# Six fillers fewer ahead of the first key products, and earlier scores in the last two attentions of a two-layer decoder

## The diff under test

The first block of fillers has 6 instead of 12, and the 2 fillers ahead of the first turn of stage e go. In stage d TensorE makes scores 2 and 3 right after scores 0 and 1, ahead of the second keys and the values; on ScalarE the value copies and the second masked queries move from step 1 to step 3, behind that step's exponentials; its copies stand ahead of the exponentials of a step, with a lag of 3; VectorE's second key terms move from step 1 to 2, and GpSimd adds them behind its first division. In stage e scores 2 and 3 go ahead of the queries 2 and 3, whose banks change.

```diff
-        LAG_D, LAG_E = 2, 3
+        LAG_D, LAG_E = 3, 3
...
-        KEEP_BUSY_A = (12, 1, 8)
+        KEEP_BUSY_A = (6, 1, 8)
         KEEP_BUSY = (5, 4, 5, 11)
-        KEEP_BUSY_E = (2,)
+        KEEP_BUSY_E = ()
...
-        E_SCORES, E_MIXED = (3, 4, 5, 1), 2
+        E_QUERIES, E_SCORES, E_MIXED = (2, 0), (3, 4, 5, 1), 2
...
                 scores(0)
+                scores(2)
                 keys(1)
                 values(0)
                 values(1)
-                scores(2)
...
-                    ps = claim(1 + i % 2, (qc_done, i + 1))
+                    ps = claim(E_QUERIES[i % 2], (qc_done, i + 1))
...
                 scores(0)
+                scores(2)
                 queries(2)
                 queries(3)
-                scores(2)
...
                 for k in range(AH // 2 + LAG_D):
+                    m = k - LAG_D
+                    if m >= 0 and m % 2:
+                        act.wait_ge(d_pt, m + 1)
+                        if m >= 4:
+                            act.wait_ge(d_av, m - 3)
+                        copy(ptd[:, m % 4, :], bank[6 + m % 2][:]).then_inc(d_eva, 1)
                     if k < AH // 2:
                         act.wait_ge(d_max, k + 1)
...
-                    if k == 1:
+                    if k == 3:
 
                         act.wait_ge(d_v_ps, 1)
                         act.wait_ge(d_zero, 1)
...
                         masked_queries(1)
-                    m = k - LAG_D
-                    if m >= 0 and m % 2:
-                        act.wait_ge(d_pt, m + 1)
-                        if m >= 4:
-                            act.wait_ge(d_av, m - 3)
-                        copy(ptd[:, m % 4, :], bank[6 + m % 2][:]).then_inc(d_eva, 1)
...
-                    copy(qc[:, 2 * i:2 * i + 2, :], bank[1 + i % 2][:, 0:2 * P].rearrange("p (a n) -> p a n", a=2)).then_inc(qc_done, 1)
+                    copy(qc[:, 2 * i:2 * i + 2, :], bank[E_QUERIES[i % 2]][:, 0:2 * P].rearrange("p (a n) -> p a n", a=2)).then_inc(qc_done, 1)
...
-                    if k == 1:
+                    if k == 2:
                         key_terms(1)
...
-            pool.wait_ge(d_rope, 4)
-            pool.tensor_tensor(kt[:, 1, :], kt[:, 1, :], k_sin[:, 1, :], ALU.add).then_inc(d_kt, 1)
             for m in range(AH // 2):
+                if m == 1:
+                    pool.wait_ge(d_rope, 4)
+                    pool.tensor_tensor(kt[:, 1, :], kt[:, 1, :], k_sin[:, 1, :], ALU.add).then_inc(d_kt, 1)
                 divide(m, d_rec, d_norm, pd, sum_d, (1,))
```

## The computation

```python
x = _layernorm(x + _L0_attn_ref(x, ...))      # stage a: linear attention
x = _layernorm(x + _L0_xattn_ref(ctx, x, ..)) # stage b: two graph attention layers
x = _layernorm(x + _L0_ffn_ref(x, ...))       # stage c: ternary gated ffn
x = _layernorm(x + _L1_attn_ref(x, ...))      # stage d: below
x = _layernorm(x + _L1_xattn_ref(x, ctx, ..)) # stage e: cross attention, 16 heads
x = _layernorm(x + _L1_ffn_ref(x, ...))       # stage f: mixture of 8 experts

# stage d, 16 heads of 16, causal
q, k, v = (proj(Wq), proj(Wk), proj(Wv))
q = q * cos + rotate_half(q) * sin
k = k * cos + rotate_half(k) * sin
scores = jnp.einsum('bhqd,bhkd->bhqk', q, k) / math.sqrt(HD)
attn = jax.nn.softmax(jnp.where(causal, -jnp.inf, scores), axis=-1)
out = jnp.einsum('bhqk,bhkd->bhqd', attn, v)
```

## Baseline

| | us |
|---|---|
| time, median of 3 runs (174.18 to 175.03) | 174.2 |
| time of the profiled execution | 174.23 |
| its span, slowest core (cores 171.0 to 172.4) | 172.4 |
| PE busy | 158.3 (92%) |
| DVE busy | 99.8 (58%) |
| ACT busy | 87.0 (50%) |
| POOL busy | 46.2 (27%) |
| fillers, all stages, 75 of them | 25.2 |

### One profiled run, no edit

The page is one execution under the profiler, slowest core; times in us unless marked ns, Lnnn a source line. Parts: engine busy times, 40 slices in busy tenths (PEclk is TensorE's granted clock), DMA queues, the critical chain, the costliest instruction groups (busy, mean ns, idle before and its releaser), DMA issues.

```text
span 172.4 us, 2998 instructions; the slowest of 8 cores (171.0 to 172.4 us)
## 1 busy us (share of the span) xinstructions
PE 158.3 (92%) x1035; PEld 119.3 (69%) x1035; DVE 99.8 (58%) x315; ACT 87.0 (50%) x243; POOL 46.2 (27%) x66
## 2 busy tenths in 40 slices
PE   6999999999999999899879989899987989999990
PEld 5886898886899687778657767657754565465660
DVE  1046489977899967465645698541697334421213
ACT  2032879892799868166521777612785301422220
POOL 2400125639634504950111233210242101000001
PEclk9998999999999999999999999999999999999997
DMA  5999899999606402007999000191000000000000
GB/s 163 200 321 258 190 214 389 350 216 386 228 6 207 162 0 96 3 0 184 311 265 316 25 0 4 36 278 55 0 2 0 0 4 0 0 0 0 0 0 30
DMA packets 5683, 21.11 MB, mean 122 GB/s; under 512 B 1253, under 2 KB 2277, under 8 KB 5093
## 3 DMA queue, kind: packets, MB, share of 16 engines
q1 hardware_dynamic: 5669, 20.93, 41.8%
HBM read 20.80 MB, written 0.13 MB: 121 GB/s over the span
## 4 chain that ended last, share of the span: by engine, by line
PE 52%; issue 20%; DVE 16%; ACT 9%; POOL 2%; POOLq 0%; DVEq 0%; ACTq 0%
PE bank L347 7%; PE bank L352 7%; PE bank L632 4%; PE bank L555 3%; DVE nl L1238 3%; PE bank L811 2%; PE bank L562 2%; PE bank L678 2%; ACT pb L1104 2%; PE bank L700 2%; ACT pb L1006 2%; PE bank L516 2%; PE bank L821 2%; PE bank L727 2%; DVE nmax_e L1401 2%
## 5 line engine op out<-in xcount | busy, mean ns | idle before, releaser
L352 PE MATMUL bank<-warm 128*128 128x512 f32 x75 | 25.2, 457 | 1.4 <-DVE warm L1192 1.4
L1469 POOL TENSOR_TENSOR rstd<-mean_var,minus_half 128x1 f32<-128x1 f32 x9 | 5.2, 581 | 67.8 <-DVE mean_var L1176 67.8
L347 PE MATMUL bank<-ident_block,pb 128*128 128x128 f32 x128 | 19.9, 278 | 3.2 <-POOL pb L1475 1.4
L347 PEld LDWEIGHTS bank<-ident_block,pb 128*128 128x128 f32 x128 | 14.7, 142 | 8.4 <-issue 3.1
L352 PEld LDWEIGHTS bank<-warm 128*128 128x128 f32 x75 | 14.8, 211 | 5.7 <-DVE warm L1192 1.4
L1475 POOL TENSOR_SCALAR pb<-pb,sum_b 128x256 f32<-128x256 f32 x16 | 13.3, 830 | 16.2 <-DVE sum_b L1160 16.2
L1006 ACT ACTIVATE pb<-nl,nmax_b 128x256 f32<-128x256 f32 x32 | 16.0, 505 | 2.3 <-DVE nmax_b L1238 2.1
L1238 DVE CUSTOM_DVE_ANT_0 nl<-nl,ft_mask 128x256 f32<-128x256 f32 x32 | 14.3, 486 | 0.3
L1442 DVE SCALAR_TENSOR_TENSOR ptb<-bank,combine,ptb 128x256 f32<-128x256 f32 x8 | 3.9, 484 | 14.0 <-ACT ptb L1127 14.0
L1060 ACT ACTIVATE pb<-fold_qr,nmin_d 128x256 f32<-128x256 f32 x16 | 8.0, 497 | 6.1 <-DVE nmin_d L1365 6.1
L896 ACT ACTIVATE ptb<-bank 128x512 f32<-128x512 f32 (+1 forms) x18 | 8.9, 495 | 2.4 <-PE bank L347 2.4
(11 more groups left out here) (194 smaller groups left out, 349.5 us busy)
## 6 DMA issues: line engine op xcount, KB each, us to landing
raw<-ffn_dram SPq DMA_DIRECT2D x3, 768.0 KB, 20.3
fold_o<-moe_dram SPq DMA_DIRECT2D x3, 768.0 KB, 8.6
raw<-moe_dram SPq DMA_DIRECT2D x3, 768.0 KB, 9.7
fold_q<-m_q_dram SPq DMA_DIRECT2D x1, 2048.0 KB, 28.5
fold_o<-m_o_dram SPq DMA_DIRECT2D x1, 2048.0 KB, 27.0
fold_kcq<-m_kcq_dram SPq DMA_DIRECT2D x1, 1536.0 KB, 18.9
fold_q<-moe_dram SPq DMA_DIRECT2D x2, 768.0 KB, 7.4
fold_kcq<-wd_qkv_dram SPq DMA_DIRECT2D x1, 1280.0 KB, 7.1
```

The source lines that it names most:

```text
L347: return pe.transpose(dst, src, ident[:])
L352: pe.matmul(b[:], warm[:, 0:P], warm[:], start=True, stop=True)
```

## Forecast, written ahead of the run

The prediction took TensorE to bound the start and summed 174.2 us before, minus 1.4 at the start, plus 0.4 in stage d, nothing for stage e, to 173.2 us, with a range of 171.6 to 174.9.

## Timing with the edit

Run time went up by 3.5%.

The kernel takes 180.32 us (180.11 to 180.51, 4 runs) against 174.19 us before on the same chip: a ratio of 1.0347, interval 1.0322 to 1.0372. It is slower by 6.1 us. On the two chips that the experiments got, many cores ran at a granted TensorE clock near 0.83, with the kernel before nearly all of them (191.6 us there), so spans and stages of experiments are read from cores at 0.99 or more wherever there are such.

What follows compares the result with a forecast made beforehand.

Steps and rivals of the forecast that it cites:

- some 2 us: Stage d: TensorE's forecast wait ahead of scores 4, as the second masked queries would end near 102 us.
- VectorE's minimum of step 4 near 103: Stage d: VectorE would begin this minimum near 103 us, where it began at 102.0 before.
- what the earlier steps had won: Stage d: the minimum of step 2 would start some 2.5 us sooner, with earlier steps already done by step 4.
- 0.4 us: Stage d: net forecast, the stage 0.4 us longer, as later scores 4 give back the earlier start.
- 1.4 us expected: Start: with six fillers fewer, the key block would end near 7.2 us instead of 8.6, a gain of 1.4 us.
- the landing near 4.3 us: Start: key weights issued at 1.16 us would land 3.1 us later, letting keys start about 2.5 us sooner.
- the 6.6 us: Start: moment when TensorE's clock was assumed to rise as before; five of eight keys would take twice 0.22 us.
- The way to 175.6 us: Start, slower case: clock rises only after keys and values, both taking 3.46 us; with stage d's 0.4, 175.6 us; slower: 0.20.
- nothing expected: Stage e: two fillers, 0.5 us at most, against ScalarE's wait for the later queries; counted as nothing.
- ScalarE's wait for the later queries: Stage e: ScalarE would now wait for the later queries; no size given, set against fillers of 0.5 us at most.

## Looking back

### Why the prediction was wrong

The forecast was 173.2 us, with a range of 171.6 to 174.9; the kernel took 180.3 us, against 174.2 before.

**The main cause.** The change puts ScalarE's second masked queries behind the exponentials of step 3, and TensorE needs them for scores 4. It stands idle for 3.59 us in stage d, on every core, and its granted clock falls from 1.00 to 0.50. On the slowest core it is still there at 114 us, more than 11 us after the wait. Stage d takes 32.7 to 35.4 us instead of 28.5. On the slowest core its 6.9 us more, less 0.6 won in stage e, are the loss. With the masked queries put back at step 1 alone, the wait is 0.36 us, the clock stays at 1.00 and the stage takes 26.9 us.

**Stage d: the wait was seen, its price was not.** The forecast had the masked queries end near 102 us and scores 4 wait for them some 2 us; they ended at 102.13, but the wait was 3.59. Some 2 us is the way from 99.80, where scores 4 began before, to 102; with scores 2 moved ahead, TensorE was done with the first turn (the transposes of step 0) at 98.64. The forecast then charged only the delay of scores 4, with VectorE's minimum of step 4 near 103 (it began at 104.31), less what the earlier steps had won, and came to 0.4 us. That is the step that failed: stage d was 6.9 us longer on the slowest core. With 13 fillers in the wait, and scores 4 as late as in the change, the clock stayed at 1.00 and the stage took 29.7 us, so 1.2 of the 6.9 are the late scores, less what the earlier steps won, and 5.7 are the clock. The forecast did think of the clock, but only for the start, where TensorE had been idle; it did not ask what an idle stretch of several us does in the middle.

In this trace 3.59 us of idle time are followed by a clock of 0.50, on every core; where only 0.61 us stayed idle behind the fillers, it kept 1.00. The Trainium skill, "TensorE: Matmul & The Clock Gate", section "What's actually happening", has: "the default state is throttled, and activity releases the throttle". The Trainium skill, in the section "Loop structure matters more than you think" of "TensorE: Matmul & The Clock Gate", has a long DMA wait between matmuls as what lets TensorE go cold. This trace agrees with both, with a single wait, and one for ScalarE instead of a DMA.

**The start: 1.4 us expected, nothing found.** The keys were to start near 4.3 us, run at the lower clock until 6.6 and end near 7.2. On the slowest core their weights landed at 4.97 us and they started at 5.11; all eight then ran at the lower level, 0.47 us each, and ended at 8.86 us, 0.24 later than on the slowest core before. Two steps failed: the landing near 4.3 us, which was that of one core, and the clock, which was to rise at the same moment with half the fillers. No row gives the 6.6 us. With twelve fillers the keys started at 5.61 to 6.73 us by core, and all of them but one product on one core ran at the upper level. With six, four cores started them at 4.3 to 4.7 us, close to the forecast, and the other four at 5.0 to 5.3, behind 0.6 to 1.0 us of idle time; the median length of a key product was 379 ns in all eight cores before, and 568 to 635 ns after. Twelve fillers waste time at the lower level, but the keys that replace them run there too.

Stage c, up to which the two kernels differ in these fillers alone, ended at 85.8 us in the mean of the cores before and at 86.0 after, and on the last core to reach it at 86.50 and 87.15. So on these cores the clock rose later with fewer fillers. In later runs with six fillers, on cores whose clock was near 0.83, the keys had a median of 379 ns on 9 of 12 cores, and stage c ended 1.0 us sooner in the mean than on such cores with twelve; so the gain seems to hang on when the clock rises. What makes it rise sooner or later was not tried. The way to 175.6 us that the forecast named (its sum gives 175.5), a clock that rises only after keys and values, was near the truth on the slowest core for the keys; the values already took 1.87 us against 1.73 before.

**Stage e: nothing expected, 0.6 us found.** It went from 27.48 to 26.87 us. Two fillers, 0.57 us from their start to the products behind them, are gone, and ScalarE's wait for the later queries, which was to offset them, was 0.21 us. Scores 2 and 3 also moved ahead, and no run separates the two.

**The rest of the change is a gain.** With the masked queries early, the cores at full clock spanned 168.0 to 171.3 us in two profiles and their timed runs, against 171.0 to 172.4 before; the kernel with them early and all twelve fillers took 0.989 of the time before. Stage d won 1.6 us by it (28.5 to 26.9) and stage e 0.6. The early scores, the lag and the order of copies were not tried apart. One call moved to the wrong step turned this gain into a loss of 3.5%.

### What to carry to other kernels

A new wait on TensorE is not priced by its own length: ask whether the wait is long enough for the granted clock to fall, and charge the products behind it at the lower clock (here 2.08 us for 1.13), for as long as it stays there. When work is moved forward on one engine, look up what the next product of TensorE waits for on the others, and leave that piece (here 0.70 us of masked queries) where it was. A few fillers in a wait that can't be avoided are a cheap test of how much of a loss is the clock: here the kernel went from 180.3 us to 175.2, in the one execution with all cores at full clock, on another chip, and stage d from 32.7 to 35.4 us to 29.7 on every core at full clock.

### What the runs showed of the hardware that was not expected

After one wait of the same length on all cores, the clock did not come back at the same time: stage d was 32.7 us on one core and 35.4 on another, of the same program. Core 5, which lost least, by stretch:

```profile
97.00:101.00 4.00, 0.41 (x5) 0.33 (x5) 2.27 (x8) 2.39 (x11) 1.53 (x3) 1.00 0.00 2
101.00:108.00 7.00, 7.00 (x42) 5.10 (x40) 4.91 (x23) 3.11 (x11) 1.91 (x3) 0.60 0.00 0
108.00:116.00 8.00, 7.71 (x87) 6.22 (x84) 2.91 (x8) 3.80 (x12) 1.27 (x2) 0.92 0.30 87
```

Its clock was back soon after 109 us, where core 3 stayed at 0.50 beyond 114. It also fell later: on core 5 scores 4 began at 100.70 us and still took 1.13 us, and the clock fell only behind them, after 102 us, where on core 3 it had fallen before the wait ended. TensorE shows busy throughout the stretch at 0.50 behind the wait on both, so the busy share of the profile did not tell them apart. Why the cores differ was not tried.
